# First eight tiles in phases with transposes on TensorE, the first loads side by side, and y2 ahead of the attention products at the end

### Which function is being tuned?

```python
def block(x):                                    # x: (32, 2048, 1024) f32
    x = x + 0.5 * ffn(layernorm(x))              # y1
    x = x + attn(layernorm(x))                   # y2
    return x + 0.5 * ffn(layernorm(x))           # y3

def ffn(u):  return u @ sign(Wf).T               # 1024 x 1024, one weight for both

def attn(u):                                     # 16 heads of 64, no softmax
    q, k, v = phi(u @ Wq.T + bq), phi(u @ Wk.T + bk), u @ Wv.T + bv   # phi = elu + 1
    kv = einsum('bhnd,bhne->bhde', k, v)         # sum over the whole sequence
    num = einsum('bhnd,bhde->bhne', q, kv)
    den = einsum('bhnd,bhd->bhn', q, k.sum(n))[..., None] + 1e-6
    return (num / den).reshape(B, N, D) @ Wo.T + bo
```

### What was edited?

The first eight tiles leave the slot loop and go through phases: all eight first feed-forwards, then all eight key projections; the slot loop then starts with value and query for these tiles and takes up its other stages at tile 8. In the phases tiles are turned by TensorE (a matmul with an identity into `pT`, which lies in pKV's banks) and copied out by ScalarE instead of by DMA; the norm of the first feed-forward moves from VectorE to ScalarE there; `pA`/`pB` and `pC`/`pB` alternate as targets; eight input tiles are loaded ahead instead of four. The key, value and query weights are issued at once (the query weight as one load), where the key weight waited for five signs; SyncE stores the first eight y1, after the value weight has landed. While the loop has no new first feed-forward yet, the key-value update stands behind the query product. In the slots without queries VectorE takes the bias add and y2 ahead of the two attention products. The diff, cut to its core:

```diff
+        phk = lambda z: flat2(att[:, 4 + z // 4, 2 * (z % 4):2 * (z % 4) + 2, :]) if z < NS else ek[:, :]
+        u1b = lambda f: flat2(att[:, 2, 2 * (f % 4):2 * (f % 4) + 2, :]) if f < NS else u1[:, :]
...
+        u0b = lambda a: ek[:, :] if a < NS and a % 2 else u0[:, :]
+        u0f = lambda f: u2fm[:, f % 2, :, :] if f < NS else u0fm[:, :, :]
+        kbb = lambda i: u2[:, :] if i < NS and i % 2 else kb[:, :]
+        ident = sb("ident", [P, P], BF16)
...
+        pT = pKV[:, :, :].bitcast(BF16).rearrange("p b (c n) -> p b c n", n=P)
+        fps = lambda f: pB if f < NS and f % 2 else pA
+        kps = lambda i: pC if i < NS and i % 2 == 0 else pB
...
             load_x(0)
             for c in range(8):
-                load_wf(c)
-                if c in (1, 4, 6):
-                    load_x((1, 4, 6).index(c) + 1)
+                e.dma_start(out=stg[:, c, :], in_=wfT[c * P:(c + 1) * P, :]).then_inc(gStg[c], 16)
+                if c % 2:
+                    if c < 7:
+                        load_x((c + 1) // 2)
+            for a in range(4, NS):
+                if a == 7:
+                    e.wait_ge(sSw, 8)
+                load_x(a)
+            e.wait_ge(gWv, 16)
+            for f in range(NS):
+                e.wait_ge(vY1, f + 1)
+                e.dma_start(out=y1scr[f], in_=xb(f)).then_inc(dY1s[f], 16)
...
-            e.wait_ge(sSw, 5)
+            e.memset(ident[:, :], 1.0).then_inc(gMem, 1)
+            e.wait_ge(gMem, 5)
+            e.affine_select(out=ident[:, :], in_=ident[:, :], pattern=[[-1, P]], compare_op=ALU.is_equal,
+                            fill=0.0, base=0, channel_multiplier=1).then_inc(gMem, 1)
             e.dma_start(out=wk[:, :, :], in_=wkT.rearrange("(c p) d -> p c d", p=P)).then_inc(gWk, 16)
             e.dma_start(out=bk1[:, :], in_=bk[0:1, :].broadcast_to([P, D])).then_inc(gBk, 16)
             e.dma_start(out=wv[:, :, :], in_=wvT.rearrange("(c p) d -> p c d", p=P)).then_inc(gWv, 16)
             e.dma_start(out=bqs[:, :], in_=bqc[:, :]).then_inc(gBq, 16)
+            e.dma_start(out=wq[:, :, :], in_=wqT.rearrange("(c p) d -> p c d", p=P)).then_inc(gWq, 16)
...
+            for a in range(4):
+                stats0(a)
+                neg_mean0(a)
+            for f in range(NS):
+                resid1(f)
+                if f == 0:
+                    v.wait_ge(sSw, 8)
+                stats1(f)
+                if f + 4 < NS:
+                    stats0(f + 4)
+                    neg_mean0(f + 4)
+                if f >= 4:
+                    v.wait_ge(tT1, f - 3)
+                norm1(f)
+            v.wait_ge(gBk, 16)
+            v.tensor_scalar(bk1[:, :], bk1[:, :], 1.0, None, ALU.add).then_inc(vBk, 1)
+            v.wait_ge(vBk, 1)
+            for i in range(NS):
+                if i == 1:
+                    v.wait_ge(sU0, NS)
+                for h in range(2):
+                    k_half(i, h)
+                if i >= 1:
+                    phi_k(v, i - 1)
+            phi_k(v, NS - 1)
...
+                if hasN and not hasQ:
+                    v.wait_ge(tN, 2 * n + 2)
+                    mult_attn(v, n, 0)
+                    mult_attn(v, n, 1)
+                if 0 <= t < NT:
                     v.wait_ge(vY2, t + 1)
                     bn_two(v, 2, yb)
...
+            def norm0(a):
+                rstd1(a)
+                e.wait_ge(sR1, a + 1)
+                e.wait_ge(vNm1, a + 1)
+                sn[0] += 1
+                e.activation(nm1[:, a, :], nm1[:, a, :], AF.Identity, scale=rs1[:, a, :]).then_inc(sC, 1)
+                e.wait_ge(sC, sn[0])
                 if a >= 2:
-                    e.wait_ge(vU0, a - 1)
-                rstd(e, mv1[:, a % 2, 1:2], ln1[:, a % 2, :], rs1[:, a % 2, :], sR1)
+                    e.wait_ge(tT0, a - 1)
+                e.activation(u0b(a), xb(a), AF.Identity, bias=nm1[:, a, :], scale=rs1[:, a, :]).then_inc(sU0, 1)
...
+            def evict0(a):
+                e.wait_ge(tT0, a + 1)
+                if a >= 2:
+                    e.wait_ge(tF, a - 1)
+                e.copy(u0f(a), pT[:, 0, :, :]).then_inc(sT0, 1)
+
+            def evict1(f):
+                e.wait_ge(tT1, f + 1)
+                e.copy(u1fm[:, f // 4, f % 4, :, :], pT[:, 1, :, :]).then_inc(sT1, 1)
+
+            def sign(c):
+                e.wait_ge(gStg[c], 16)
+                e.sign(sw[:, c, :], stg[:, c, :]).then_inc(sSw, 1)
...
+            e.wait_ge(gMem, 6)
+            norm0(0)
+            for c in range(0, 2):
+                sign(c)
+            evict0(0)
+            norm0(1)
+            for c in range(2, 4):
+                sign(c)
+            evict0(1)
+            norm0(2)
+            for c in range(4, 6):
+                sign(c)
+            norm0(3)
+            for c in range(6, 8):
+                sign(c)
+            for f in range(NS):
+                if f + 2 < NS:
+                    evict0(f + 2)
+                rstd2(f)
+                if f + 4 < NS:
+                    norm0(f + 4)
+                if f >= 2:
+                    evict1(f - 2)
+            for i in range(NS):
+                if i < 2:
+                    evict1(NS - 2 + i)
+                exp_k(i)
...
+            def transp0(a):
+                e.wait_ge(sU0, a + 1)
+                if a >= 1:
+                    e.wait_ge(sT0, a)
+                for c in range(8):
+                    mm = e.transpose(pT[:, 0, c, :], u0b(a)[:, c * P:(c + 1) * P], ident[:, :])
+                mm.then_inc(tT0, 1)
+
+            def transp1(f):
+                e.wait_ge(vU1, f + 1)
+                if f >= 1:
+                    e.wait_ge(sT1, f)
+                for c in range(8):
+                    mm = e.transpose(pT[:, 1, c, :], u1b(f)[:, c * P:(c + 1) * P], ident[:, :])
+                mm.then_inc(tT1, 1)
...
+            e.wait_ge(gMem, 6)
+            transp0(0)
+            e.wait_ge(sT0, 1)
+            for c in range(8):
+                if c == 2:
+                    transp0(1)
+                e.wait_ge(sSw, c + 1)
+                for h in range(2):
+                    mm = e.matmul(pA[:, h, :], u0f(0)[:, c, :], sw[:, c, h * 512:(h + 1) * 512],
+                                  start=(c == 0), stop=(c == 7))
+            mm.then_inc(tF, 1)
+            transp0(2)
+            for f in range(1, NS):
+                if f >= 2:
+                    e.wait_ge(vY1, f - 1)
+                e.wait_ge(sT0, f + 1)
+                for h in range(2):
+                    mm = proj_half(e, fps(f)[:, h, :], lambda c: u0f(f)[:, c, :], sw, h)
+                mm.then_inc(tF, 1)
+                if f + 2 < NS:
+                    transp0(f + 2)
+                if f >= 2:
+                    transp1(f - 2)
+            e.wait_ge(gWk, 16)
+            for i in range(NS):
+                e.wait_ge(sT1, i + 1)
+                if i == 1:
+                    e.wait_ge(vY1, NS)
+                if i >= 2:
+                    e.wait_ge(vKb, 2 * i - 2)
+                for h in range(2):
+                    proj_k(i, h)
+                if i < 2:
+                    transp1(NS - 2 + i)
```

More of the change, by code:

```diff
@@ L34, with xbuf, xuse @@
 NEND = NT + LQ - LN
+NS = 8
 HEADS = ((0, 2), (3, 1))
+def xbuf(t):
+    return t if t < NS else (t - NS) % NX
+def xuse(t):
+    return 1 if t < NS else (t - NS) // NX + 1 + (xbuf(t) < NS)
 def ybuf(t):
@@ L89, in build_nc @@
         stg = att[:, 0:4, :, :].rearrange("p g a b -> p (g a b)").bitcast(F32).rearrange("p (s n) -> p s n", n=D)
+        flat2 = lambda ap: ap.rearrange("p a b -> p (a b)")
+        x7 = flat2(att[:, 3, 0:4, :]).bitcast(F32)
+        xb = lambda t: x7 if t == NXY else xy[:, xbuf(t), :]
+        phk = lambda z: flat2(att[:, 4 + z // 4, 2 * (z % 4):2 * (z % 4) + 2, :]) if z < NS else ek[:, :]
+        u1b = lambda f: flat2(att[:, 2, 2 * (f % 4):2 * (f % 4) + 2, :]) if f < NS else u1[:, :]
         rd = sb("rd", [P, 2, 512], F32)
@@ L104, in build_nc @@
         st = sb("st", [P, 3, 2, 6], F32)
-        mv1 = sb("mv1", [P, 2, 2], F32)
+        mv1 = sb("mv1", [P, NS, 2], F32)
         mv2 = sb("mv2", [P, 2, 2], F32)
         mv3 = sb("mv3", [P, 2, 2], F32)
-        ln1 = sb("ln1", [P, 2, 1], F32)
+        ln1 = sb("ln1", [P, NS, 1], F32)
         ln2 = sb("ln2", [P, 2, 1], F32)
         ln3 = sb("ln3", [P, 2, 1], F32)
-        rs1 = sb("rs1", [P, 2, 1], F32)
+        rs1 = sb("rs1", [P, NS, 1], F32)
+        nm1 = sb("nm1", [P, NS, 1], F32)
         rs2 = sb("rs2", [P, 2, 1], F32)
@@ L126, in build_nc @@
         sSw = sem("sSw")
-        dX = [sem(f"dX{b}") for b in range(NX)]
+        vNm1, sU0, sT0, sT1, tT0, tT1 = [sem(n) for n in ("vNm1", "sU0", "sT0", "sT1", "tT0", "tT1")]
+        dX = [sem(f"dX{b}") for b in range(NS)]
         dU0T = sem("dU0T")
@@ L130, in build_nc @@
         dU2T = [sem(f"dU2T{b}") for b in range(2)]
+        dY1s = [sem(f"dY1s{b}") for b in range(NS)]
         dY1o = [sem(f"dY1o{b}") for b in range(NX)]
@@ L141, in build_nc, with spilled @@
```

(201 more changed lines are left out.)

### What does the profiler show before the change?

One profiled execution on the slowest core, in us unless ns is written; L12 is line 12 of the kernel. 1 busy time (PEld: TensorE's weight loads), 2 busy tenths in 40 slices (PEclk: granted clock), 3 DMA queues, 4 the chain that ended last, 5 costly groups with the idle time before them and its releaser, 6 DMA issues.

```text
span 1567.6 us, 24748 instructions; the slowest of 8 cores (1548.9 to 1567.6 us)
## 1 busy us (share of the span) xinstructions
PE 1415.8 (90%) x7533; PEld 625.2 (40%) x7680; DVE 1051.3 (67%) x1690; ACT 580.3 (37%) x1097; POOL 86.9 (6%) x167
## 2 busy tenths in 40 slices
PE   1159999999999999999999999999999999988778
PEld 0024444434434444444444444444444444333333
DVE  1226666767767777777777777777777775666665
ACT  2003323324344343443334343443434433444442
POOL 0000000100000000000000000000000000000000
PEclk9669999999999999999999999999999999999999
DMA  9854446543545455544455554554456533354444
GB/s 226 117 111 117 124 118 129 118 111 104 126 108 136 114 137 132 145 133 123 128 139 148 118 124 130 149 134 135 121 129 149 132 85 89 118 138 130 125 128 128
DMA packets 245822, 200.08 MB, mean 128 GB/s; under 512 B 207488, under 2 KB 207488, under 8 KB 245696
## 3 DMA queue, kind: packets, MB, share of 16 engines
q1 hardware_dynamic: 222336, 121.67, 34.8%
q0 software_dynamic: 23360, 76.82, 17.0%
HBM read 89.40 MB, written 67.11 MB: 100 GB/s over the span
## 4 chain that ended last, share of the span: by engine, by line
PE 76%; DVE 8%; DMA 6%; issue 5%; ACT 5%; SPq 1%; DVEq 0%; ACTq 0%; POOLq 0%
PE pB L453 23%; PE pC L453 23%; PE pA L453 14%; PE pA L545 12%; DMA u0fm<-u 5%; ACT rd L377 2%; DVE xy L355 2%; PE pB L474 1%; ACT rd L379 1%; DVE xy L352 1%; PE pKV L514 1%; DVE st L239 1%; DVE st L240 1%; SPq L163 1%; DVE xy L305 1%
## 5 line engine op out<-in xcount | busy, mean ns | idle before, releaser
L372 ACT ACTIVATE ln<-mv,epsc 128x1 f32<-128x1 f32 x192 | 55.9, 291 | 665.0 <-DVE mv L243 665.0
L453 PE MATMUL pA<-sw,u0fm 128*128 128x512 bf16 x970 | 243.6, 392 | 59.9 <-DMA u0fm<-u 56.4
L453 PE MATMUL pB<-wo,att 128*128 128x512 bf16 x989 | 235.3, 387 | 27.9 <-DVE xy L355 26.0
L453 PE MATMUL pB<-wk,u1fm 128*128 128x512 bf16 x983 | 228.3, 381 | 9.1 <-ACT rd L377 3.6
L453 PE MATMUL pC<-sw,u2fm 128*128 128x512 bf16 x1016 | 231.0, 379 | 3.6 <-DVE xy L366 3.2
L545 PE MATMUL pA<-u1fm,wq 128*128 128x512 bf16 x1024 | 232.2, 379 | 0.0
L453 PE MATMUL pC<-wv,u1fm 128*128 128x512 bf16 x999 | 226.4, 379 | 2.5 <-ACT rd L377 1.2
L453 PEld LDWEIGHTS pA<-sw,u0fm 128*128 128x128 bf16 x1008 | 96.2, 100 | 195.9 <-issue 97.2
L453 PEld LDWEIGHTS pB<-wo,att 128*128 128x128 bf16 x1024 | 100.7, 99 | 154.8 <-issue 41.8
L355 DVE TENSOR_TENSOR xy<-pB,xy 128x1024 f32<-128x1024 f32 x64 | 78.4, 1225 | 115.1 <-PE pB L453 113.2
L453 PEld LDWEIGHTS pC<-sw,u2fm 128*128 128x128 bf16 x1024 | 99.9, 98 | 124.8 <-issue 4.8
(11 more groups left out here) (83 smaller groups left out, 1274.4 us busy)
## 6 DMA issues: line engine op xcount, KB each, us to landing
xy<-x SPq DMA_DIRECT2D x64, 512.0 KB, 3.9
y1scr<-xy POOLq DMA_DIRECT2D x64, 512.0 KB, 4.0
xy<-y1scr POOLq DMA_DIRECT2D x64, 512.0 KB, 4.2
out<-xy SPq DMA_DIRECT2D x64, 512.0 KB, 2.9
att<-wfT SPq DMA_DIRECT2D x8, 512.0 KB, 11.5
wk<-wkT POOLq DMA_DIRECT2D x1, 2048.0 KB, 25.9
wv<-wvT POOLq DMA_DIRECT2D x1, 2048.0 KB, 39.3
wq<-wqT POOLq DMA_DIRECT2D x8, 256.0 KB, 9.5
```

The source lines that it names most:

```text
L372: e.activation(tmp, var, AF.Ln, bias=epsc[:, :]).then_inc(sC, 1)
L453: mm = e.matmul(dst, lhs(c), w_sb[:, c, h * 512:(h + 1) * 512], start=(c == 0), stop=(c == 7))
```

### What were the times without the change?

| | us |
|---|---|
| time, median of 3 runs (lowest to highest) | 1564.34 (1563.34 to 1572.14) |
| the profiled execution: its own time | 1569.18 |
| the profiled execution: span of the slowest core (core 0) | 1567.6 |
| busy: TensorE / VectorE / ScalarE / GpSimd | 1415.8 / 1051.3 / 580.3 / 86.9 |
| loads, issue to landing (median): first weight x8 / key weight / value weight / query weight x8 | 11.5 / 25.9 / 39.3 / 9.5 |

### Faster or slower?

Change in run time: -4.3%.

| | before | after |
|---|---|---|
| time, median (lowest to highest) | 1563.84 us (1562.82 to 1572.14), 4 runs | 1498.55 us (1496.15 to 1501.31), 4 runs |
| ratio to before, 95% interval | | 0.9572 [0.9535, 0.9609] |
| span of the profiled core | 1567.6 us (core 0) | 1497.7 us (core 5) |
| TensorE busy | 1415.8 us, 90% | 1425.9 us, 95% |

A forecast was written before the change was run, and what follows sets the result against it. The prediction took TensorE to bound the kernel between its two ends, with waits at the start and end. About 30 us from the start and 30 us from the end sum to 60 us, giving 1504 us, range 1482 to 1530.

The forecast's parts named there:

- The start: Before the first three products: TensorE's 73.8 us of waits for DMA transposes go; about 30 us are gained.
- The first product's end: At the start: the key weight's load runs beside the first weight; first product ends at about 45 us, some 40 idle.
- The phase behind it: After the first product: VectorE and ScalarE need about 6 us a tile, idling TensorE 10 to 15 us over seven tiles.
- The end: Last fifteen slots: bias add and y2 leave the loop with ScalarE; 10.14 us becomes 8.1 us a slot, 30 us gained.
- The way to a slower kernel: Cast loads hold first weight until about 85 us; products behind y2 stretch slots to 11.2 us: 1590 us, slower chance 0.03.

### Why was the prediction right?

The forecast was 1504 us with a range of 1482 to 1530; 1498.55 us was measured. Both mechanisms were named rightly; the sizes came close in part because errors inside the start cancelled.

- **The start, forecast 30 us.** The step: TensorE's waits for DMA transposes, 73.8 us in front of the first three feed-forward products, go, and the first weight and the slower phase give most of it back. Between the two traces the start gained 32.5 us on the slowest cores; against the kernel before, the change without its order at the end was 28.3 us faster. The cause was shown by putting DMA transposes back into the phases: the time rose by 29.7 us, and by 39.1 us where the key weight's load was held in both kernels. In the second of these TensorE waited 71.8 us for transposes again. Without TensorE's transposes the rest of the start is worth little: the order at the end alone would leave 1526.8 us (an estimate: 1564.94 us before less 38.1), and with DMA transposes in the phases the kernel took 1528.20 us with the loads issued at once and 1520.83 us with the key weight's load held, as it was before. Not all of the 73.8 us was a transpose under way. The three were issued late too, as SyncE's queue in the kernel before shows:

```profile
9.49 10.33 SPq L170 DMA_TRANSPOSE u0fm<-u  x1
...
46.40 4.00 SPq L170 DMA_TRANSPOSE u0fm<-u  x1
...
74.92 6.28 SPq L170 DMA_TRANSPOSE u0fm<-u  x1
```

  From these issues to the products at 34.62, 61.85 and 84.79 us it was 25.1, 15.4 and 9.9 us, 50.4 us in all; the other 23.4 us passed ahead of the issue.
- **The first product's end, forecast about 45 us.** The step: the key weight's load runs beside the first weight and delays it. It ended at 45.39 us; TensorE was idle for 35.6 us until then, where some 40 were forecast. The delay is a loss inside the change: with that load held until five signs were done, the first product ended at 28.97 us and the kernel took 1481.72 us, 16.8 us less.
- **The phase behind it, forecast about 6 us a tile and 10 to 15 us idle.** From the first product's end to the eighth's, 45.39 to 84.09 us, it was 5.5 us a tile, and TensorE's waits in it came to 5.7 us (0.39 + 4.81 + 0.50), all for ScalarE's copies of turned tiles. This term was too large. Against that the sum had no price for the transposes themselves, 11.1 us of TensorE's time: 50 to 55 us of idling were forecast up to the eighth product and 41.3 us came, so that the start's 30 us were met partly by luck.
- **The end, forecast 30 us from fifteen slots at 8.1 us.** The step: with y2 ahead of the attention products the bias add and y2 leave the loop between VectorE and ScalarE, and TensorE's own work of 7.6 us a slot sets the pace, with some slack. The mechanism was right and the slack was not there: a slot took 7.57 us where it had taken 10.14, with TensorE busy for 40.00 us of 40 at the granted clock 1.00. The fifteen slots together became 38.0 us shorter. Putting the old order back brought the slot to 10.13 us and the time to 1536.63 us, 38.1 us more. That is the larger part of the 65.3 us.
- **The way to a slower kernel, 1590 us.** It needed the first weight to land at about 85 us and the attention matmuls to wait for products behind y2. The last sign began at 43.18 us, and in the slots at the end no attention matmul waited for VectorE.

So the main cause of the 65.3 us is twofold and shown: VectorE's order at the end (38.1 us when put back) and the transposes on TensorE at the start (29.7 us when taken away). The two add up to 67.8 us, 2.5 us above the measured gain; kernels timed at different times differ by 1 to 2 us, and that the two simply add up was not tested. The loads side by side take 16.8 us off what the change could have gained. Whether transposes on TensorE would gain as much without the phases stays open.

### What carries over to other kernels?

A DMA transpose issued while a kernel's weights are landing can land late: here one that landed about 3.4 us (median) after its issue in the steady part took 10 to 25 us from issue to product at the start. So at the start let an idle engine turn the tile. Issue loads in the order in which they are needed, and hold those needed later; the DMA engines were as busy either way, and 16.8 us lay between. In a loop across three engines, look for work that stands between two waits without being needed there: moving two adds of 1.2 us ahead of a wait for ScalarE took 2.57 us off a slot.

### What had not been expected of the hardware

- Issuing a transpose can itself hold the queue: with DMA transposes in the phases and the loads issued at once, one DMA_TRANSPOSE occupied SyncE's queue for 29.96 us and the next, issued right behind it, for 14.39 us; from 81 us on one mostly took 1.2 us. In the kernel before the first took 10.33 us.
- Products were slow after the idle start, and the granted clock tells only part of it. In the kernel before the granted clock was 0.83 over the first 160 us and 0.50 (1.2 GHz) in 50 to 60 us, where TensorE ran no product; over the same 160 us of the changed kernel it was 0.98. The first three feed-forward products took 5.46, 5.50 and 5.97 us, against 3.62 us for one later on; but around the first of them, in 30 to 40 us, the granted clock was 1.00. The mean over the slowest core rose from 0.976 to 0.994. What this is worth by itself was not measured.
